# Convolution taps read from PSUM by halves, and x_dbl products ahead of most z products

### What does this kernel compute?

```python
xz = einsum('bld,ed->ble', layernorm(x), W_in)      # 256 -> 1024 channels
xc, z = split(xz, 2)                                 # 512 channels each
xc = silu(causal_conv(xc, conv_w, 4 taps) + conv_b)  # one filter per channel
x_dbl = einsum('ble,fe->blf', xc, W_x)               # 512 -> 33: delta, B, C
delta = softplus(x_dbl[..., :1])
dA, dBx = exp(delta * A), delta * B * xc[..., :16]
h_t = dA_t * h_(t-1) + dBx_t                         # scan along the 64 rows of a batch
y = (h * C).sum(-1) + xc * D
out = einsum('ble,de->bld', y * silu(z), W_out)
```

### Which lines change?

The padded copy goes. The three earlier taps are read from the `xc` unit's PSUM bank, shifted by `back` columns inside each batch, and added to all but the first `back` columns. VectorE does that by halves (18 operations of up to 512 columns in place of 9 of 1,024). Chunk 1's products on ScalarE are read from PSUM too, by halves, and come in another place of its order. A bank is free for a z unit only when its taps are done. On TensorE `project_x(1)` to `project_x(3)` come ahead of z units 1 and 2, and ScalarE does z units 1 and 2 after the exponential.

```diff
-        XCP = view(EC, B, S + TAPS - 1)
+        tap_products = view(TAPS - 1, B, S)
...
+        def conv_rows(c, n):
+
+            cols = slice(HALF * n, HALF * n + HALF)
+            return (xc_bank[2 * c + n].rearrange("p (b s) -> p b s", b=B // 2),
+                    CV[:, c, cols].rearrange("p (b s) -> p b s", b=B // 2))
+
+        def conv_done(c, n):
+
+            return (TAPS - 1) * (2 * CONV_DVE.index(c) + n + 1)
...
-            pool.memset(XCP[:, :, :, 0:TAPS - 1], 0.0).then_inc(pad_ready, 1)
...
+            cv = CV[:, CONV_POOL, :].rearrange("p (b s) -> p b s", b=B)
             for k in range(TAPS - 1):
-                pool.wait_ge(tap_ready, k + 1)
+                back = TAPS - 1 - k
+                pool.wait_ge(tap_ready, 2 * (k + 1))
                 wait(pool, pool_conv_step, k)
-                pool.tensor_tensor(CV[:, CONV_POOL, :], CV[:, CONV_POOL, :], tap_product(k), ALU.add).then_inc(pool_conv_step, 1)
+                pool.tensor_tensor(cv[:, :, back:], cv[:, :, back:], tap_products[:, k, :, back:], ALU.add).then_inc(pool_conv_step, 1)
...
             def conv_input(c):
                 for n in range(2):
                     act.wait_ge(xc_mm, 2 * c + n + 1)
                     act.activation(CV[:, c, HALF * n:HALF * n + HALF], xc_bank[2 * c + n], ACT.Identity,
...
-                    act.copy(XCP[:, c, 8 * n:8 * n + 8, TAPS - 1:],
-                             xc_bank[2 * c + n].rearrange("p (b s) -> p b s", b=8)).then_inc(xc_ready, 1)
...
             def conv_tap(k):
-                act.wait_ge(xc_ready, 2 * (CONV_POOL + 1))
-                act.activation(tap_product(k).rearrange("p (b s) -> p b s", b=B), XCP[:, CONV_POOL, :, k:k + S], ACT.Copy,
...
+                back = TAPS - 1 - k
+                for n in range(2):
+                    ps, _ = conv_rows(CONV_POOL, n)
+                    act.activation(tap_products[:, k, 8 * n:8 * n + 8, back:], ps[:, :, 0:S - back], ACT.Copy,
+                                   scale=tap_weight(CONV_POOL, k)).then_inc(tap_ready, 1)
...
             conv_input(0)
             conv_input(1)
             conv_tap(0)
+            conv_tap(1)
             conv_input(2)
+            conv_tap(2)
             conv_silu(CONV_ORDER[0])
-            conv_tap(1)
             conv_input(3)
-            conv_tap(2)
+            conv_silu(CONV_ORDER[1])
             z_silu(0)
-            conv_silu(CONV_ORDER[1])
-            z_silu(1)
             conv_silu(CONV_ORDER[2])
-            z_silu(2)
             conv_silu(CONV_ORDER[3])
...
-            for u in range(EC - 1, 2 * EC):
+            for u in range(1, 2 * EC):
                 z_silu(u)
...
-            for i, c in enumerate(CONV_DVE):
-                dve.wait_ge(tap_last, 2 * (c + 1))
-                dve.wait_ge(xc_ready, 2 * (c + 1))
-                cv = CV[:, c, :].rearrange("p (b s) -> p b s", b=B)
-                for k in range(TAPS - 1):
...
-                    dve.scalar_tensor_tensor(cv, XCP[:, c, :, k:k + S], w, cv, ALU.mult, ALU.add).then_inc(conv_step, 1)
+            for c in CONV_DVE:
+                for n in range(2):
+                    dve.wait_ge(tap_last, 2 * c + n + 1)
+                    ps, cv = conv_rows(c, n)
+                    for k in range(TAPS - 1):
+                        back = TAPS - 1 - k
+                        if k > 0:
+                            dve.wait_ge(conv_step, conv_done(c, n) - (TAPS - 1) + k)
+                        dve.scalar_tensor_tensor(cv[:, :, back:], ps[:, :, 0:S - back], tap_weight(c, k), cv[:, :, back:],
+                                                 ALU.mult, ALU.add).then_inc(conv_step, 1)
...
                 if n == 0:
-                    pe.wait_ge(xc_ready, EC + c + 1)
+                    pe.wait_ge(conv_step, conv_done(EC // 2 + c // 2, c % 2))
...
             pe.wait_ge(wx_ready, 4)
+            pe.wait_ge(conv_step, conv_done(0, 1))
+            pe.wait_ge(tap_ready, 2 * (TAPS - 1))
             project_x(0)
             z_unit(0)
-            z_unit(1)
-            z_unit(2)
             project_x(1)
             project_x(2)
             project_x(3)
+            z_unit(1)
+            z_unit(2)
             z_unit(3)
             z_unit(4)
```

More of the change, by code:

```diff
@@ L326, in build @@
         g_wo_mm, g_x1_ready, g_stat = (sem(n) for n in ("g_wo_mm", "g_x1_ready", "g_stat"))
-        pad_ready, xc_mm, xc_ready = sem("pad_ready"), sem("xc_mm"), sem("xc_ready")
+        xc_mm = sem("xc_mm")
         tap_ready, pool_conv_step = sem("tap_ready"), sem("pool_conv_step")
@@ L359, in group, with tap_weight @@
             return g // GS, g // SB % NC, g % SB
-        def tap_product(k):
-            return (XCS[:, CONV_ORDER[2], :], XCS[:, CONV_ORDER[3], :], Z[:, EC - 1, :])[k]
+        def tap_weight(c, k):
+            return vec[:, V_CW + TAPS * c + k:V_CW + TAPS * c + k + 1]
+        def conv_rows(c, n):
[4 more added lines that the diff above has]
+            return (TAPS - 1) * (2 * CONV_DVE.index(c) + n + 1)
         def xnt_bank(k, g):
@@ L814, in _ @@
             act.preload_act_table(ACT.Silu)
-            act.wait_ge(pad_ready, 1)
             def conv_input(c):
@@ L821, in conv_input @@
                     act.activation(CV[:, c, HALF * n:HALF * n + HALF], xc_bank[2 * c + n], ACT.Identity,
-                                   bias=vec[:, V_CB + c:V_CB + c + 1],
-                                   scale=vec[:, V_CW + TAPS * c + TAPS - 1:V_CW + TAPS * (c + 1)]).then_inc(tap_last, 1)
-                    act.copy(XCP[:, c, 8 * n:8 * n + 8, TAPS - 1:],
-                             xc_bank[2 * c + n].rearrange("p (b s) -> p b s", b=8)).then_inc(xc_ready, 1)
+                                   bias=vec[:, V_CB + c:V_CB + c + 1], scale=tap_weight(c, TAPS - 1)).then_inc(tap_last, 1)
             def conv_tap(k):
-                act.wait_ge(xc_ready, 2 * (CONV_POOL + 1))
-                act.activation(tap_product(k).rearrange("p (b s) -> p b s", b=B), XCP[:, CONV_POOL, :, k:k + S], ACT.Copy,
-                               scale=vec[:, V_CW + TAPS * CONV_POOL + k:V_CW + TAPS * CONV_POOL + k + 1]).then_inc(tap_ready, 1)
+                back = TAPS - 1 - k
[3 more added lines that the diff above has]
+                                   scale=tap_weight(CONV_POOL, k)).then_inc(tap_ready, 1)
             def conv_silu(c):
@@ L836, in conv_silu @@
                 else:
-                    act.wait_ge(conv_step, (TAPS - 1) * (CONV_DVE.index(c) + 1))
+                    act.wait_ge(conv_step, conv_done(c, 1))
                 act.activation(XCS[:, c, :], CV[:, c, :], ACT.Silu).then_inc(xcs_ready, 1)
@@ L1283, in _ @@
                             blk.unsqueeze(1).broadcast_to([P, 2 * NC, HC])).then_inc(qg_step, 1)
-            for i, c in enumerate(CONV_DVE):
-                dve.wait_ge(tap_last, 2 * (c + 1))
-                dve.wait_ge(xc_ready, 2 * (c + 1))
-                cv = CV[:, c, :].rearrange("p (b s) -> p b s", b=B)
-                for k in range(TAPS - 1):
-                    w = vec[:, V_CW + TAPS * c + k:V_CW + TAPS * c + k + 1]
-                    if k > 0:
-                        dve.wait_ge(conv_step, (TAPS - 1) * i + k)
-                    dve.scalar_tensor_tensor(cv, XCP[:, c, :, k:k + S], w, cv, ALU.mult, ALU.add).then_inc(conv_step, 1)
+            for c in CONV_DVE:
[8 more added lines that the diff above has]
+                                                 ALU.mult, ALU.add).then_inc(conv_step, 1)
             dve.wait_ge(aexp_ready, 1)
```

### Where does the old version spend its time?

How to read it: one execution, slowest core, us unless ns; L and a number is a source line. 1 busy time by engine, 2 the same in 40 slices (tenths; PEclk the granted TensorE clock), 3 DMA queues, 4 the chain that set the end, 5 groups by cost and what they waited for, 6 DMA issues and landing times.

```text
span 263.7 us, 5787 instructions; the slowest of 8 cores (258.4 to 263.7 us)
## 1 busy us (share of the span) xinstructions
PE 227.2 (86%) x2131; PEld 180.7 (69%) x2131; DVE 196.8 (75%) x617; ACT 161.6 (61%) x434; POOL 105.9 (40%) x106
## 2 busy tenths in 40 slices
PE   0766999979999999999699993799918999999795
PEld 0435687868888887888577862786605888868664
DVE  3369659897888999999987963846994789726903
ACT  3243559869888888888759821489807422553210
POOL 0121219885784749676420005005970250240400
PEclk9996899999999999999989999599986999999957
DMA  7999552027201532122000004000000000000000
GB/s 148 261 240 286 173 61 82 0 82 199 60 25 30 167 104 66 42 62 61 2 4 0 4 1 127 4 1 0 2 1 0 0 0 4 0 2 0 2 0 20
DMA packets 7875, 15.33 MB, mean 58 GB/s; under 512 B 1440, under 2 KB 4768, under 8 KB 7840
## 3 DMA queue, kind: packets, MB, share of 16 engines
q1 hardware_dynamic: 7840, 14.89, 21.0%
HBM read 14.75 MB, written 0.13 MB: 56 GB/s over the span
## 4 chain that ended last, share of the span: by engine, by line
PE 56%; DVE 21%; ACT 8%; issue 7%; DMA 3%; POOL 3%; SPq 1%; POOLq 0%; DVEq 0%
PE psT L1554 9%; PE psOK L1493 8%; PE psOK L1501 7%; DVE arena L1293 5%; PE psOK L1568 5%; PE psS L1538 4%; PE psS L1751 4%; DMA arena<-wk 3%; PE psOK L1589 2%; DVE stat L935 2%; PE psT L1751 2%; PE psOK L1576 2%; PE psT L1470 1%; DVE arena L947 1%; ACT arena L733 1%
## 5 line engine op out<-in xcount | busy, mean ns | idle before, releaser
L733 ACT ACTIVATE arena<-arena 128x256 f32<-128x256 f32 x112 | 55.5, 501 | 0.7 <-DVE arena L1043 0.7
L1043 DVE CUSTOM_DVE_ANT_0 arena<-psS,arena 128x256 f32<-128x256 f32 x128 | 46.5, 419 | 3.8 <-issue 3.8
L531 POOL TENSOR_TENSOR cl<-arena,ch 128x1024 fp32r<-128x1024 f32 x8 | 20.8, 2602 | 41.4 <-DVE ch L989 41.4
L741 ACT COPY arena<-psT 128x512 f32<-128x512 f32 x64 | 33.8, 579 | 2.8 <-PE psT L1554 2.8
L1554 PE MATMUL psT<-cst,arena 128*128 128x128 f32 x256 | 34.2, 277 | 0.5 <-ACT arena L741 0.5
L1554 PEld LDWEIGHTS psT<-cst,arena 128*128 128x128 f32 x256 | 30.0, 142 | 3.1 <-ACT arena L741 0.8
L581 POOL TENSOR_TENSOR arena<-arena,cst 128x256 f32<-128x256 f32 x16 | 11.0, 689 | 39.2 <-DVE arena L1049 39.0
L1293 DVE SCALAR_TENSOR_TENSOR arena<-arena,vec 128x1024 f32<-128x1024 f32 x9 | 19.8, 2204 | 5.7 <-ACT arena L824 5.5
L1470 PE MATMUL psT<-cst,arena 128*128 128x128 f32 x32 | 7.1, 388 | 17.7 <-DVE arena L947 17.7
L1501 PE MATMUL psOK<-wvh,ch 128*128 128x256 f32 x64 | 20.0, 312 | 2.1 <-DVE KL L1026 2.1
L733 ACT ACTIVATION_READ_ACCUMULATOR arena<-arena 128x1 f32 x112 | 21.6, 193 | 0.0
(11 more groups left out here) (244 smaller groups left out, 592.0 us busy)
## 6 DMA issues: line engine op xcount, KB each, us to landing
arena<-ctx_tail SPq DMA_DIRECT2D x8, 512.0 KB, 4.1
win_then_head<-mask_head SPq DMA_DIRECT2D x8, 384.0 KB, 3.8
arena<-mask_tail SPq DMA_DIRECT2D x8, 256.0 KB, 6.3
X<-x SPq DMA_DIRECT2D x4, 256.0 KB, 6.7
win_then_head<-winT SPq DMA_DIRECT2D x1, 1024.0 KB, 12.9
arena<-wqkv SPq DMA_DIRECT2D x1, 768.0 KB, 4.5
late_weights<-woutT SPq DMA_DIRECT2D x1, 512.0 KB, 14.4
arena<-wq SPq DMA_DIRECT2D x1, 256.0 KB, 7.0
```

The source lines that it names most:

```text
L531: pool.tensor_tensor(cl[h][:, :, :], ctx_t[h], ch[h][:, :, :].bitcast(F32), ALU.subtract).then_inc(cl_ready, 1)
L733: act.activation(SM[g % 2][:, k, :], SM[g % 2][:, k, :], ACT.Exp, bias=least(g, k), scale=-1.0, accum_out=sums[:, g % 4, k:k + 1]).then_in ...
L741: act.copy(PT[g % 2][:, 2 * h:2 * h + 2].rearrange("p k t q -> p (k t q)"), psT[h][:, :]).then_inc(pt_ready, 1)
L1043: dve.tensor_tensor_reduce(SM[g % 2][:, k, :], ps_s[k][:, TAIL * (g % 2):TAIL * (g % 2) + TAIL], msk_b[s % 2][:, TAIL * j:TAIL * j + TAIL] ...
```

### How fast was the old version?

| what | value |
|---|---|
| time, median of 3 runs | 263.93 us (263.33 to 265.19) |
| span of the profiled execution, slowest core | 263.7 us (cores: 258.4 to 263.7) |
| TensorE busy | 227.2 us, 86% |
| VectorE busy | 196.8 us, 75% |
| ScalarE busy | 161.6 us, 61% |
| GpSimd busy | 105.9 us, 40% |
| granted TensorE clock, mean of this core | 0.935 |

### Did it help?

Run time went down by 2.6%.

The changed kernel takes 257.51 us (256.52 to 257.78, 4 runs) where the kernel before takes 264.02 us (263.33 to 265.19, 4 runs) on the same chip. The medians differ by 6.5 us. The ratio of the runs is 0.9742, with a 95% interval of 0.9714 to 0.977, which is 6.8 us less (6.1 to 7.6). The slowest core's profiled span is 255.7 us, and was 263.7.

The account below looks back on a forecast made before the run. VectorE's tap additions were taken to bound the stage. With PSUM additions, a longer ScalarE queue and four z units, the sum over states starts 6.3 us sooner, cut to 6 for new waits: 257.9 us, range 255.3 to 260.8.

Parts of the forecast that it names:

- The delay: VectorE's last four tap additions, beside GpSimd's work: 3.2, 3.4, 2.4 and 4.3 us, about 8 us over their own cost.
- An addition from PSUM: VectorE's 18 new half-size tap additions, one operand in PSUM: 0.70 us each, seemingly untouched by GpSimd.
- ScalarE's longer queue ahead of the first Silu: Six chunk 1 products ahead of the first Silu: it ends near 184.0 us, against 182.4; TensorE loses some 1.5 us.
- Four z units in place of two: TensorE after the fourth x_dbl product: four z units at 1.38 us, 5.5 us in all, to 198.5 us.
- The chain to `hC`: From the absolute value to hC, 4.6 us: ready by 197 us, hidden behind the four z units.
- The strongest counter-case: GpSimd slows PSUM additions too, last Silu near 197.6, two more z units behind: about 266.7 us; slower by over 1%: 0.03.
- The low clock: TensorE after waiting over 6 us: clock at 0.50, last x_dbl product 2.79 us and next z unit 2.08 us.
- The sum: Sum over states starts at 198.5 us in place of 204.8: 6.3 us less, taken as 6 for the new waits.
- From the last addition to the end of the fourth x_dbl product: Chunk 3's additions end near 189.5 us, the four Silu near 191, the fourth x_dbl product near 193.

### Why was the prediction right?

The forecast was 257.9 us, from 255.3 to 260.8; measured were 257.51 us. "The stretch" is the time from the start of the first Silu of a convolution chunk to the start of the sum over states. It took 23.4 us in the kernel before and 15.4 in the changed one. Runs on other chips are told by this distance, since their whole times are longer for both kernels.

**The main cause, and it is shown.** VectorE's tap additions had both tensor operands in SBUF and made almost no progress while GpSimd's operations ran; with one operand in PSUM they run at full pace. Twelve additions of a half take 8.9 us beside a busy GpSimd in the changed kernel. With that operand alone put back into SBUF, halves, order and waits untouched, they take 17.4 us, and the stretch grows from 15.4 to 24.1 us, longer than the 23.4 of the kernel before. The six additions of that run that have no GpSimd operation beside them take 4.46 us, as they do from PSUM. The other way round, the kernel before with GpSimd's work left out or put off until its additions are done has a stretch of 15.8 us, and takes 270.5 us where the kernel before takes 276.8 on that chip.

**The delay was sized by about 8 us over the additions' own cost.** Right: from the first Silu to the last there were 16.3 us, and 8.7 with GpSimd silent, 7.6 less, where ScalarE's own queue is the limit. In the changed kernel there are 7.2 us, and the last Silu starts at 188.64 us in place of 197.62.

**An addition from PSUM was costed at 0.70 us, untouched by GpSimd.** That rested on a single pair of operations beside one of GpSimd's. It measured 0.74, with the same spread of 715 to 746 ns on every core whether GpSimd was at work or not.

**ScalarE's longer queue ahead of the first Silu was to cost 1.5 us.** This term was mis-sized: it is 0.8 us (means of 10.6 and 11.4 us from the first in-projection product). Four of the six products for chunk 1 took 2.35 us, 0.59 each and not 0.65, and without the copies each input was served when TensorE had it ready, so the queue was shorter when the products began.

**Four z units in place of two stand behind the last x_dbl product.** Right as a cost: 5.67 us (191.25 to 196.92) where 5.5 were forecast. The chain to `hC` was to hide behind them, and does: it ends at 194.92 us and the sum starts at 196.76. What the forecast took as part of the package is worth nothing by itself: with the old order put back in the changed kernel the stretch is 14.7 us, 0.6 less than 15.4. The new order alone, on the kernel before, makes the stretch 2.5 us longer. The strongest counter-case was slowed additions with the new order on top, for 2.7 us more than before. The run with the operand back in SBUF is that case, and its stretch is only 0.7 us longer than that of the kernel before, 1.5 with the longer queue ahead of it.

**The low clock was named beside the wait.** It was there, 0.50 with a product of 2.79 us, but little of it was on the path. With 44 transposes of no use put into the wait of the kernel before, the product took 1.50 us and only 0.75 to 0.85 us reached the sum over states, since the chain through ScalarE and VectorE to `hC` was the next to wait for.

**The sum was 6.3 us, rounded to 6; the stage gave 7.2 and the time 6.5.** The stage gained more than forecast. From the last addition to the end of the fourth x_dbl product the forecast let 3.5 us pass (189.5 to 193); it took 2.63 (188.62 to 191.25). The additions also ended some 0.6 us earlier in the stage than forecast. Behind the stage a part was lost again. The stage gained 7.2 us in the mean of the eight cores, and their spans only 6.6 (means of 260.6 and 254.0 us). In the profiled execution the cores reached the stage 0.4 us later in the mean, and from the sum to the end they took 58.2 us in place of 58.0. So two errors of opposite sign met, and that the forecast came within 0.4 us of the measured time is partly luck. The second loss is a matter of the clock in the last layer. The chain of two cores of the changed kernel, core 0 and then core 5, at the same place (L1908 is a set of eight transposes, of which core 0 has only four in its chain; the eight take 1.2 us there and 1.8 on core 5):

```profile
241.24 0.67 PE psT L1908 x4
...
242.35 1.84 PE psT L1908 x8
```

Four of the eight cores find their transposes after a wait at the low clock and need 58.9 us from the sum to the end; four need 57.4 to 57.7. Before, one core needed 58.9 and seven 57.7 to 57.9. That one was the slowest core of the kernel before. Which core meets the low clock varied; why was not tried.

### What carries over to other kernels?

Look at the longest of a group of equal VectorE operations and not at the mean: a maximum of 4.3 us beside a median of 1.3 suggests that it waits inside itself, and the timeline of GpSimd shows beside what. If the data is in PSUM anyway, read one operand there instead of copying it to SBUF first. If not, look at GpSimd's work that nobody waits for. Here, with three of GpSimd's additions left out and its weight split put off, the gain was nearly the same; what putting off the split brings alone was not tried, and it slowed one later VectorE operation from 0.42 to 1.10 us. When a change bundles a reordering with such a cure, check the order for itself, since here it was worth less than nothing.

### What did the runs show of the hardware?

VectorE and GpSimd did not work side by side; they took turns. In the kernel before, the addition that started at 193.26 us took 4.33 us: GpSimd's subtraction ran from 192.22 to 196.50, and the addition ended 1.1 us after it, where an undisturbed one takes 1.3. The loss was on both sides: GpSimd's weight cast took 2.45 us among VectorE's additions from SBUF, and 1.47 once they read PSUM; the subtraction took 4.28 and then 3.48. The cast in the kernel before:

```profile
189.69 2.45 POOL L550 CAST q_high<-arena 128x1536 fp32r<-128x1536 f32 x1
```

The Trainium skill, "SBUF — State Buffer", section "Who interferes with whom", says that a VectorE instruction with two SBUF inputs contends with a GpSimd instruction that reads SBUF, since its second input comes through a read interface that the two share, and that one with at most one SBUF input does not contend outside the two-port modes. The traces agree: 17.41 us against 8.91 for the same twelve additions.

The chips differed by more than this change brings. On two other chips TensorE was granted 0.81 over whole stages, and the same kernel before took 277.45 and 278.44 us where the first chip took 264.02. Here is one such stretch of time, of core 4 of the kernel before with the 44 transposes added (busy PE, PEld, DVE, ACT, POOL, then the granted clock):

```profile
180.00:190.00 10.00, 10.00 (x74) 6.61 (x76) 9.45 (x5) 9.20 (x13) 7.67 (x4) 0.81 0.01 2
190.00:200.00 10.00, 10.00 (x105) 7.57 (x97) 7.03 (x4) 3.57 (x7) 5.33 (x2) 0.81 0.00 1
```

The Trainium skill, "TensorE: Matmul & The Clock Gate", section "Part 1: The HAM clock gate", tells of a peak-current limiter that takes a whole die to 13/16 of the clock once three of its cores run dense matmuls. The value agrees with the 0.81 of these rows. Two things do not. On the first chip no core was granted 0.81 at any time, with the same products on all eight: only 1.00 and 0.50. And a die did not go down as a whole: in the profile of the kernel before with the new order alone, cores 0 and 1 were granted 0.81 for 80 us each, and cores 2 and 3 of the same die never.
